# Inverse roots of the normalisations as powers on GpSimd

## The edit

`halves` holds -0.5 everywhere. GpSimd adds the epsilon to the variance, raises it to the power of -1/2 (`rstd`) and forms `nmr`; for the root mean square VectorE scales the sum and adds the epsilon (`rms`), and GpSimd takes the power (`irms`). ScalarE's square roots and VectorE's reciprocals of the norms are gone. The semaphore `std_ok` becomes `rstd_ok`, and `irms_ok` is new.

```diff
@@ -175,7 +175,7 @@
         z = z_id[:, :].rearrange("p (j c) -> p j c", c=C)
         stats = sb("stats", [P, J, 6])
         mv = sb("mv", [P, J, 2])
-        std = sb("std", [P, J])
+        halves, less = sb("halves", [P, J]), sb("less", [P, J])
         rstd = sb("rstd", [P, J])
         nmr = sb("nmr", [P, J])
         hT = sb("hT", [P, P, J])
...
@@ -599,11 +599,6 @@
             for l in range(2):
                 eng.activation(silu_cb[:, l, :], ones[:, :], ACT.Copy, scale=silu_c[:, l:l + 1]).then_inc(silu_ok, 1)
-            def roots(n, b):
-
-                eng.wait_ge(var_ok, 4 * (n - 1) + b + 1)
-                eng.activation(std[:, 4 * b:4 * b + 4], mv[:, 4 * b:4 * b + 4, 1], ACT.Sqrt, bias=tb("eps")[:, 0:1]).then_inc(std_ok, 1)
-
             def normalise(n, b):
                 eng.wait_ge(nmr_ok, 4 * (n - 1) + b + 1)
...
@@ -613,10 +608,8 @@
             def layer_norm(n, spread, lag=1, behind=None):
                 for b in range(4 + lag):
-                    if 1 <= b < 5:
-                        normalise(n, b - 1)
                     if b < 4:
-                        roots(n, b)
+                        normalise(n, b)
                     if b >= lag:
                         eng.wait_ge(hT_up, 4 * (n - 1) + b - lag + 1)
                         spread(b - lag).then_inc(hT_ok, 1)
...
@@ -733,11 +726,6 @@
                 eng.activation(oT[:, 512 * b:512 * b + 512], ps[:, 4 + b % 2, :], ACT.Copy).then_inc(oT_ok, 1)
                 eng.activation(oT2[:, 512 * b:512 * b + 512], ps[:, 4 + b % 2, :], ACT.Square).then_inc(oT2_ok, 1)
-            def root_of_squares(b):
-
-                eng.wait_ge(ssq_up, b + 1)
-                eng.activation(rms[:, 4 * b:4 * b + 4], ssq[:, 4 * b:4 * b + 4], ACT.Sqrt, bias=tb("eps")[:, 1:2], scale=1.0 / C).then_inc(rms_ok, 1)
-
             def modulate(b):
                 eng.wait_ge(hT_up, 12 + b + 1)
...
@@ -756,31 +744,23 @@
                 eng.activation(hid[:, u, 512 * b:512 * b + 512], ps[:, b, :], ACT.Relu, bias=ebs[:, u:u + 1]).then_inc(hid_ok, 1)
             attended(0)
-            root_of_squares(0)
             attended(1)
-            roots(4, 0)
             normalise(4, 0)
-            root_of_squares(1)
             modulate(0)
             high_part(0)
             attended(2)
-            roots(4, 1)
             normalise(4, 1)
-            root_of_squares(2)
             modulate(1)
             attended(3)
             high_part(1)
-            roots(4, 2)
             normalise(4, 2)
             bias_e(0, 0)
             bias_e(1, 1)
             eng.wait_ge(ebs_ok, 2)
             relu_eb(0, 0, order_of(0, 0), 0)
-            root_of_squares(3)
             relu_eb(1, 0, order_of(1, 0), 1)
             relu_eb(0, 1, order_of(0, 1), 0)
             modulate(2)
-            roots(4, 3)
             relu_eb(1, 1, order_of(1, 1), 1)
             normalise(4, 3)
             high_part(2)
...
@@ -825,6 +805,19 @@
             eng.iota(pos, pattern=[[1, T]], base=0, channel_multiplier=0).then_inc(fill_ok, 1)
+            def inverse(n, b):
+
+                at = slice(4 * b, 4 * b + 4)
+                eng.wait_ge(var_ok, 4 * (n - 1) + b + 1)
+                eng.tensor_scalar(rstd[:, at], mv[:, at, 1], EPS_LN, None, ALU.add)
+                seq(eng.tensor_scalar(less[:, at], mv[:, at, 0], -1.0, None, ALU.mult))
+                eng.tensor_tensor(rstd[:, at], rstd[:, at], halves[:, at], ALU.pow).then_inc(rstd_ok, 1)
+                eng.wait_ge(rstd_ok, 4 * (n - 1) + b + 1)
+                eng.tensor_tensor(nmr[:, at], less[:, at], rstd[:, at], ALU.mult).then_inc(nmr_ok, 1)
+
+            seq(eng.memset(halves[:, :], -0.5))
+            for b in range(4):
+                inverse(1, b)
             eng.wait_ge(gate_ok, 1)
             eng.wait_ge(ld_att, 8 * 16)
             eng.tensor_tensor(wo_g[:, :], wqkvo[:, 3, :], gate[:, 0, 0, :], ALU.mult).then_inc(wo_ok, 1)
...
@@ -834,6 +827,8 @@
             eng.wait_ge(wT_ok, 10)
             eng.tensor_tensor(wo1_g[:, :], wo1_g[:, :], gate[:, 1, 0, :], ALU.mult).then_inc(wo_ok, 1)
+            for b in range(4):
+                inverse(2, b)
             def gather(b):
                 if b >= 4:
...
@@ -863,6 +858,8 @@
             eng.wait_ge(angV_ok, 2)
             eng.memset(vpad[:, :, :, 1, :], 0.0).then_inc(vz_ok, 1)
+            for b in range(4):
+                inverse(3, b)
             eng.wait_ge(trig_ok, 2)
             for b in range(4):
...
@@ -883,10 +880,29 @@
             for v in (-2, -1):
                 gate_w(*expert_of(0, v, 0))
-            for b in range(4):
+
+            def gated(b):
                 eng.wait_ge(oT_ok, b + 1)
                 eng.wait_ge(u_ok, b + 1)
                 eng.tensor_tensor(yT[:, 512 * b:512 * b + 512], oT[:, 512 * b:512 * b + 512], uT[:, 512 * b:512 * b + 512], ALU.mult).then_inc(yT_ok, 1)
+
+            def inverse_rms(b):
+                at = slice(4 * b, 4 * b + 4)
+                eng.wait_ge(rms_ok, b + 1)
+                eng.tensor_tensor(irms[:, at], rms[:, at], halves[:, at], ALU.pow).then_inc(irms_ok, 1)
+
+            gated(0)
+            inverse_rms(0)
+            gated(1)
+            inverse(4, 0)
+            inverse_rms(1)
+            gated(2)
+            inverse(4, 1)
+            inverse_rms(2)
+            gated(3)
+            inverse(4, 2)
+            inverse_rms(3)
+            inverse(4, 3)
             for v in range(E1 - 1):
                 gate_w(*expert_of(0, v, 0))
...
@@ -1354,29 +1370,29 @@
                 for b in range(5):
-                    before_ = slice(4 * b - 4, 4 * b)
                     if b < 4:
                         arrived, value = fetch(b)
-                    if b >= 1:
-                        eng.wait_ge(std_ok, 4 * (n - 1) + b)
-                        inverted = seq.note(eng.reciprocal(rstd[:, before_], std[:, before_]))
-                    if b < 4:
                         eng.wait_ge(arrived, value)
                         for j in range(4 * b, 4 * b + 4):
                             ins = eng.bn_stats(stats[:, j, :], x[:, j, :])
                         stats_done = seq.note(ins)
                     if b >= 1:
-                        seq.wait(inverted)
-                        eng.scalar_tensor_tensor(out=nmr[:, before_], in0=mv[:, before_, 0], scalar=-1.0, in1=rstd[:, before_], op0=ALU.mult,
-                                                 op1=ALU.mult).then_inc(nmr_ok, 1)
+                        centred(n, b - 1)
                     if b < 4:
                         seq.wait(stats_done)
-                        for j in range(4 * b, 4 * b + 4):
-                            ins = eng.bn_aggr(mv[:, j, :], stats[:, j, :])
-                        ins.then_inc(var_ok, 1)
-                    if b >= 1:
-                        for j in range(4 * b - 4, 4 * b - 4 + LN_V[n][b - 1]):
-                            eng.tensor_scalar(z[:, j, :], x[:, j, :], mv[:, j, 0:1], rstd[:, j:j + 1], ALU.subtract, ALU.mult).then_inc(zV_ok, 1)
+                        moments(b)
+
+            def moments(b):
+
+                for j in range(4 * b, 4 * b + 4):
+                    ins = eng.bn_aggr(mv[:, j, :], stats[:, j, :])
+                ins.then_inc(var_ok, 1)
+
+            def centred(n, b):
+
+                eng.wait_ge(nmr_ok, 4 * (n - 1) + b + 1)
+                for j in range(4 * b, 4 * b + LN_V[n][b]):
+                    eng.tensor_scalar(z[:, j, :], x[:, j, :], mv[:, j, 0:1], rstd[:, j:j + 1], ALU.subtract, ALU.mult).then_inc(zV_ok, 1)
             layer_norm(1, lambda b: (x_in[b // 2], 16))
...
@@ -1642,10 +1658,15 @@
                                       ps[:, bank:bank + 2, 0:2 * P].rearrange("p h (g n) -> p h g n", g=2),
                                       cmask.rearrange("p (g h) n -> p h g n", g=2)[:, heads], ALU.mult).then_inc(sc_ok, 1)
+            def root(b):
+
+                at = slice(4 * b, 4 * b + 4)
+                eng.wait_ge(ssq_up, b + 1)
+                eng.tensor_scalar(rms[:, at], ssq[:, at], 1.0 / C, EPS_RMS, ALU.mult, ALU.add).then_inc(rms_ok, 1)
+
             def add_linear(b):
-
-                eng.wait_ge(rms_ok, b + 1)
-                seq(eng.reciprocal(irms[:, 4 * b:4 * b + 4], rms[:, 4 * b:4 * b + 4]))
+                eng.wait_ge(irms_ok, b + 1)
+
                 eng.wait_ge(xb_ok, 2)
                 eng.wait_ge(attn_up, 4 + b + 1)
                 for jj in range(4):
...
@@ -1654,24 +1675,13 @@
                                                  op0=ALU.mult, op1=ALU.add)
                 r.then_inc(x_ok, 1)
-            def moments(b):
+            def last_moments(b):
                 eng.wait_ge(x_ok, 8 + b + 1)
                 for j in range(4 * b, 4 * b + 4):
                     ins = eng.bn_stats(stats[:, j, :], x[:, j, :])
                 seq(ins)
-                for j in range(4 * b, 4 * b + 4):
-                    ins = eng.bn_aggr(mv[:, j, :], stats[:, j, :])
-                ins.then_inc(var_ok, 1)
-
```

(32 more changed lines are left out.)

## The computation

```python
def _layernorm(x, axis=-1, eps=1e-05):
    m = jnp.mean(x, axis=axis, keepdims=True)
    v = jnp.var(x, axis=axis, keepdims=True)
    return (x - m) / jnp.sqrt(v + eps)

def _srmsnorm(y):                      # EPS = 1e-06
    ms = jnp.mean(jnp.square(y), axis=-1, keepdims=True)
    return y * jax.lax.rsqrt(ms + EPS)
...
h = _layernorm(x, axis=-1) * (1 + ca) + sa
x = x + ga * _L0_attn_ref(h, ...)      # autocorrelation attention
h = _layernorm(x, axis=-1) * (1 + cb) + sb
x = x + gb * _L0_ffn_ref(h, ...)       # top-1 of 8 experts
h = _layernorm(x, axis=-1) * (1 + ca) + sa
x = x + ga * _L1_attn_ref(h, ...)      # linear attention, out = _srmsnorm(out), u * out
h = _layernorm(x, axis=-1) * (1 + cb) + sb
x = x + gb * _L1_ffn_ref(h, ...)       # shared expert and top-3 of 15
```

## Baseline

| what | us |
|---|---|
| time, median of 3 runs (381.41 to 386.6) | 383.3 |
| the profiled execution's own time | 384.41 |
| its span | 382.6 |
| TensorE matmul busy (share of the span) | 330.1 (86%) |
| VectorE busy | 261.4 (68%) |
| ScalarE busy | 156.8 (41%) |
| GpSimd busy | 85.5 (22%) |

### Its profile

One profiled execution on the slowest core, in us unless ns is written; L12 is line 12 of the kernel. 1 busy time (PEld: TensorE's weight loads), 2 busy tenths in 40 slices (PEclk: granted clock), 3 DMA queues, 4 the chain that ended last, 5 costly groups with the idle time before them and its releaser, 6 DMA issues.

```text
span 382.6 us, 7788 instructions
## 1 busy us (share of the span) xinstructions
PE 330.1 (86%) x2515; PEld 284.0 (74%) x2515; DVE 261.4 (68%) x889; ACT 156.8 (41%) x304; POOL 85.5 (22%) x92
## 2 busy tenths in 40 slices
PE   0999998778399898757998799897989999999994
PEld 0949677466399897645778577676979999999994
DVE  1755649978566665567775968754487878787867
ACT  3578225334024221416891023247444344444440
POOL 5050000000757777630164011110000000000000
PEclk9999689977689999959999799968899999999999
DMA  7600000150779999240000000000000010000003
GB/s 264 241 0 3 0 2 0 37 184 0 228 207 298 297 322 239 94 145 0 2 1 9 2 15 9 2 2 1 2 14 15 15 29 16 25 19 22 14 0 110
DMA packets 32482, 27.58 MB, mean 72 GB/s; under 512 B 3378, under 2 KB 27104, under 8 KB 32328
## 3 DMA queue, kind: packets, MB, share of 16 engines
q1 hardware_dynamic: 30548, 23.31, 20.0%
q0 software_dynamic: 1472, 3.02, 3.2%
q10 hardware_dynamic: 436, 0.92, 0.7%
HBM read 22.58 MB, written 4.65 MB: 71 GB/s over the span
## 4 chain that ended last, share of the span: by engine, by line
PE 67%; DVE 13%; ACT 7%; DMA 6%; issue 4%; POOL 2%; ACTq 0%; DVEq 0%; SPq 0%; POOLq 0%
PE ps L1277 13%; PE ps L1256 12%; PE ps L1076 4%; PE ps L1086 4%; PE ps L898 4%; PE ps L1180 3%; DMA xb<-zd,gid 3%; PE ps L1117 3%; DVE x L1762 2%; ACT z_id L611 2%; PE ps L1021 2%; PE ps L933 2%; DVE space_d L1641 1%; PE ps L1168 1%; POOL xb L841 1%
## 5 line engine op out<-in xcount | busy, mean ns | idle before, releaser
L1762 DVE SCALAR_TENSOR_TENSOR x<-ps,cw,x 128x128 f32<-128x128 f32 x240 | 63.4, 343 | 15.3 <-PE ps L1277 15.3
L756 ACT ACTIVATE space_b<-ps,ebs 128x512 f32<-128x512 f32 x64 | 43.7, 688 | 53.8 <-PE ps L1256 53.6
L1277 PEld LDWEIGHTS ps<-ew2g,space_b 128*128 128x128 f32 x512 | 60.4, 193 | 1.3
L1277 PE MATMUL ps<-ew2g,space_b 128*128 128x128 f32 x512 | 60.7, 277 | 0.0
L1256 PE MATMUL ps<-space_r 128*128 128x512 f32 x192 | 51.2, 412 | 3.5 <-ACT space_b L756 2.1
L1256 PEld LDWEIGHTS ps<-space_r 128*128 128x128 f32 x192 | 35.5, 194 | 11.3 <-issue 2.9
L841 POOL DMA_INDIRECT xb<-zd,gid x23 | 24.4, 1060 | 63.7 <-DVE gid L1513 53.8
L898 PE MATMUL ps<-tab 128*128 128x256 f32 x80 | 28.0, 515 | 7.0 <-DVE x L1580 7.0
L695 ACT ACTIVATE space_d<-ps,b1b 128x128 f32<-128x128 f32 x46 | 14.4, 363 | 47.3 <-PE ps L1076 47.3
L882 POOL TENSOR_TENSOR ew2g<-ew,gate 128x128 f32<-128x128 f32 x16 | 7.3, 457 | 103.9 <-PE ps L1277 103.9
L898 PEld LDWEIGHTS ps<-tab 128*128 128x128 f32 x80 | 20.8, 270 | 12.6 <-issue 8.7
(11 more groups left out here) (293 smaller groups left out, 565.7 us busy)
## 6 DMA issues: line engine op xcount, KB each, us to landing
space_c<-L_ffn_W SPq DMA_DIRECT2D x46, 256.0 KB, 4.6
tab<-table SPq DMA_DIRECT2D x1, 1950.5 KB, 10.2
ew<-L_ffn_eW SPq DMA_DIRECT2D x30, 64.0 KB, 1.8
x<-L_attn_hidden_states SPq DMA_DIRECT2D x2, 512.0 KB, 5.3
zd<-z_id SPq DMA_DIRECT2D x4, 256.0 KB, 2.4
xd<-x SPq DMA_DIRECT2D x4, 256.0 KB, 3.3
x<-xd SPq DMA_DIRECT2D x4, 256.0 KB, 5.6
z_id<-ytok SPq DMA_DIRECT2D x4, 256.0 KB, 3.8
```

The lines of the kernel that those rows point to most:

```text
L756: eng.activation(hid[:, u, 512 * b:512 * b + 512], ps[:, b, :], ACT.Relu, bias=ebs[:, u:u + 1]).then_inc(hid_ok, 1)
L1277: mm = eng.matmul(ps[:, 4 + b, (j % 4) * P:(j % 4 + 1) * P], hid[:, u, j * P:j * P + P], ew2g[:, u, :], start=True, stop=True)
L1762: r = eng.scalar_tensor_tensor(out=x[:, j, :], in0=ps[:, 4 + b, (j % 4) * P:(j % 4 + 1) * P], scalar=w, in1=x[:, j, :], op0=ALU.mult, op1= ...
```

## A guess before measuring

The prediction took the kernel as a chain of stages, TensorE waiting for a normalised block at each head. Savings of 2, 1 and 1 us sum to 4 us off 383.3 us: 379.3 us, range 373.5 to 385.0 us.

## Measured

Run time went up by 2.0%.

With the change the kernel takes 393.83 us (median of 4 runs, 387.84 to 396.39) beside 384.95 us before (4 runs, 381.41 to 388.07). The ratio is 1.0205, 95% interval 1.0131 to 1.0278: about 8 us more. It is a loss beyond the noise; whether it is more than 2% the interval leaves open.

A forecast was written before the change was run, and what follows sets the result against it.

The forecast's parts named there:

- GpSimd's four operations take an estimated 1.2 us: All norms: four 128x4 GpSimd operations, each about 0.18 us plus 2.1 ns a column, come with waits to 1.2 us.
- VectorE's statistics of the next block cover GpSimd's chain: Norms 2 and 3: GpSimd's chain hides under VectorE's next statistics, while VectorE loses 0.33 us of work a block.
- 2 us leave norm 1, mostly a table load: Norm 1: scale came 3.4 us after variance, with a 1.28 us table load; GpSimd needs 1.2 us, so about 2 us leave.
- The later table loads of the square root bring nothing: After the first norm: the square root's later table loads lie in waits, so removing them saves nothing.
- Norms 2 and 3 bring 1 us: Second and third norm: VectorE loses 0.33 us a block and ScalarE the root, 1 us saved for both together.
- The last stage brings 1 us: Last stage: block 3's late root is mostly hidden by TensorE's order; two reciprocals saved a block bring the rest, 1 us.
- The way to the other side: powers 1 us longer than a multiplication, 388 us: Sixteen normalised blocks each wait about 0.5 us, savings spent, about 388 us; chance 0.07 for slower by over 2%.
- the 4 us of savings: Whole kernel: the forecast's sum of savings in norm 1, norms 2 and 3 and the last stage, off 383.3 us.

## Review

### Why the prediction was wrong

Forecast were 379.3 us with a range of 373.5 to 385.0 us and a chance of 0.07 for a loss of over 2%; the change costs about 2% (1.3 to 2.8%), some 8 us.

The main cause is the length of one operation, paid once a block in norms 1 to 3: GpSimd takes 1.04 us to raise 128x4 elements to a power, five times the 0.20 us of a multiplication of that shape. With the twenty powers turned into multiplications, and every step, hop and wait kept, the kernel took 0.995 of the time before (0.9905 to 0.9995) instead of 1.0205. A smaller part of the loss, 2.9 of 7.7 us by the stages of the traces, lies in the last stage (norm 4 and the root mean square) and mostly stayed in that run; its cause is shown less far.

- *GpSimd's four operations take an estimated 1.2 us.* This step failed, and the rest hung on it. From variance to factor it was 2.09 us; with the powers turned into multiplications it was 1.26 us, so the estimate was right for the operation that it was drawn from. The price was drawn from two multiplications, 128 and 512 columns wide, and applied to another operation. For the multiplication it held (0.19 us estimated, 0.20 us measured). The Trainium skill (GPSIMD Engine Reference, 4.1 Engine selection) keeps elementwise work on VectorE, putting GpSimd at about half its speed with two inputs; the trace agrees for small tiles in direction, with 0.20 us for `nmr` on GpSimd and 0.15 us on VectorE, but the power is far beyond that.
- *VectorE's statistics of the next block cover GpSimd's chain.* They do not, and the order makes it worse: VectorE waited 0.56 us a block in norm 2 and 1.3 to 1.4 us in norm 1 (2.04 us for the last block of each), and the moments (mean and variance of the next block) that GpSimd needs next stood behind that wait: a ring of two engines. The period of a block rose from 2.1 us to 2.93 us in norm 1 and from 2.4 us to 2.93 us in norm 2. With the moments moved ahead of the wait, powers kept, it fell to 2.1 to 2.5 us, and norms 1 to 3 from 71.8 to 64.9 us. With multiplications the step held in the first three blocks of norm 2, where VectorE did not wait, and fell short by 0.44 to 0.54 us a block in norm 1.
- *2 us leave norm 1, mostly a table load.* The load did vanish, and from the first variance to the first factor it took 2.09 us instead of 3.36 us (the factor came 1.8 us earlier in the trace, 0.5 us of it because x had arrived earlier). But the ring spent that, and norm 1 took 21.5 and 21.6 us instead of 20.1 us. There was also less to gain than forecast even without the power: with multiplications TensorE waits for the modulation's weights until 9.2 us and works without a gap to 19.2 us, 0.9 us before the old start of the projections. The Trainium skill (ScalarE: Activation LUTs, What ACT_TABLE_LOAD costs) gives 1283 ns for a load and about 1380 ns more for a drain. This trace agrees on the 1283 ns and shows no drain: in the kernel before ScalarE's previous work ended at 7.61 us, the load ran from 7.63 us, and the root began at 8.93 us.
- *The later table loads of the square root bring nothing.* Nothing measured contradicts it: before norm 3 the load ran from 160.26 to 161.54 us, and the variance that it served was ready at 168.49 us.
- *Norms 2 and 3 bring 1 us.* They lost about 2.9 us and 0.5 us by the means of two traces each. With multiplications in place of the powers norm 2 was level with before (28.5 us beside 27.9 and 28.9) and norm 3 gave 2.6 us beside the mean before, so a gain was there, in norm 3 alone, and the power spent it.
- *The last stage brings 1 us.* It lost 2.9 us by the means of two traces each. The forecast looked at the root of block 3, which did come about 0.5 us sooner; the path ran through the normalisation of block 2, which now comes 2.04 us after its variance instead of 0.78 us. TensorE waits 3.5 to 3.6 us instead of 2.2 to 2.3 us, and in the stretch behind that wait the mean granted clock was 0.83 and 0.76 instead of 0.86. Most of this does not hang on the power: with multiplications TensorE still waited 2.75 us, the clock was 0.77, and the stage took 62.4 us beside 59.5 and 60.0 us before. What lowers the clock there stays open. With norms 1 to 3 put back as they were, this loss stayed in the trace (63.9 us from the first sum of squares to the transposes of the router's weights, beside 59.5 and 60.0 us before), though the time of the whole was then level with before (ratio 1.0013, 0.9955 to 1.0071), which the stages do not explain.
- *The way to the other side: powers 1 us longer than a multiplication, 388 us.* That was the mechanism in norms 1 to 3. The power is 0.84 us longer, so the condition was nearly met, and the ring paid 0.5 us a block in norm 2 and 0.8 us in norm 1. The time rose by 8 us and not by the 5 us forecast for this case, as little of the 4 us of savings was there to set against it (some 2 us by the ratio with multiplications) and the last stage lost besides. A chance of 0.07 was far too low for a step whose price no row showed.

### What to carry to other kernels

Price an operation by a row of that operation: at the same shape of 128x4 the function made the difference between 0.20 and 1.04 us on GpSimd. When a result goes to another engine and comes back, look for the ring: what the second engine needs next must be issued ahead of the wait for what it returns. Before counting a saving at the start of a stage, look at what else the next engine waits for there; in norm 1 another transfer and TensorE's own work left 0.9 us of a hoped-for 2 us.

### What the runs showed of the hardware

A power on GpSimd takes 1.01 to 1.05 us for 128x4 elements (1.33 us in one row), with a multiplication of two tiles at 0.20 us and an addition of a constant at 0.23 us in most rows (0.57 to 0.58 us in three of the sixteen of the changed kernel). Stages that the diff does not touch spread from trace to trace: the rest of the kernel outside the norms took 253.5 to 257.8 us in seven traces, and one stretch of the attention 15.1 to 15.5 us in six of them and 17.1 us in one, there with TensorE at half its clock for 10.2 us instead of 6.8 us. A difference of 2 us read from one pair of traces in a stage that the diff does not touch is therefore no evidence.
